# A two-layer graph network on one core: 55 pairs of fp32 units split into fp32r products, a longer ring of high parts, and other loads and last steps

## The chip, the cores and the metric

One core of a Trainium2 chip runs the whole program in one launch. The metric is the device time of that core in microseconds (us); the lower, the better. Sizes: N = 8192 nodes, D = 128 features, and a dense 8192 x 8192 fp32 matrix of 268 MB.

## The reference

```python
def _L0_gnn_ref(X, A_hat, w, W_agg):
    agg = jnp.matmul(jnp.matmul(A_hat, X), W_agg)
    agg = jax.nn.relu(agg)
    s = jax.nn.sigmoid(w)[:, None]
    return s * agg + (1.0 - s) * X

def _L1_gnn_ref(features, adj, weight):
    support = jnp.matmul(features, weight)
    adj_norm = adj / jnp.sum(adj, axis=1, keepdims=True)
    return jax.nn.relu(jnp.matmul(adj_norm, support)) + EPS

x = _layernorm(x + _L0_gnn_ref(x, adj, L0_gnn_w, L0_gnn_W_agg), axis=-1)
x = _layernorm(x + _L1_gnn_ref(x, adj, L1_gnn_weight), axis=-1)
```

Both layers multiply the same matrix `adj` by a tall matrix of 128 columns: first by x, then by z, the normalised result of the first layer.

## The kernel before, in words

**Tiles.** The matrix is cut into 16 row blocks r and 16 column blocks c of 512. A unit is 512 rows of one block by 128 columns (c and a chunk t of four), and is the moving side of a product into a PSUM bank of 128 x 512; the stationary side is a 128 x 128 tile of x or z. A group is a row block by two column blocks: 8 units, 2.1 MB, loaded by 16 DMAs of 128 KB, 8 issued by SP and 8 by ACT (`load_half`), and turned by DVE in four transposes of 128 x 1024 (`turn`).

**Two passes.** `plan` writes the order of the work. Pass one goes through all 16 column blocks of row blocks 0 to 15 (jobs 0 to 15; 64 units each). A unit with c < r is "both": z of block c is there already, so the matrix is used for x and for z at once. These units are split: ACT writes the high part `a_hi` in fp32r (`high`, L430), DVE the low part `a_lo` (`low`, L496), each for a pair of units, and TensorE makes six fp32r products a unit. A unit with c >= r is single: one plain fp32 product with `x_full`, which the profile shows as two MATMUL rows. Pass two (jobs 16 to 31) reads c >= r again for z, in single units. Its sums and the stored partial sums of pass one are added.

**Order.** Each engine has its own program in order of u, the number of a unit. ACT at step u first issues the loads whose buffer is free at u (with a wait on `mul_done`), then `high` for unit u + 5, then `aggregate` for a job that ended at u - 3, then `relu`. DVE turns chunks 20 units ahead (12 in row blocks above 8) and makes `low` for unit u + 4. PE does the dense layer of a job 11 units after its end. The high parts have a ring of NHI = 3 places, so the fourth pair waits until the first is multiplied. Buffers for groups: six up to row block 8 (three of `a_full`, and the second halves of the rooms of x_hi, z_hi and z_lo), three after that, nine in pass two.

**POOL** makes the norm of each row block (`row_block0`, `row_block1`), splits x and z of it into high and low parts, and, ahead of pass two, puts z together in `x_full` (`whole_z`). `x_lo` lies in the same memory as `x_full`, and `x_hi` in that of the load buffer `in_x_hi`.

**Start and end.** SP and ACT load for each group x first (`load_x`, 64 KB each) and then the matrix; ACT does this for the first six groups before all else. The gate weights w come by 16 DMAs of POOL with elements of 4 bytes (L575). ACT takes Exp of them at step 40, DVE finishes the gates at step 48. At the end DVE makes the last norm, with the root taken by POOL (L665), and SP stores it with four DMAs (L353).

## Time and profile before

| | |
|---|---|
| median of 3 runs | 1698.11 us (1697.98 to 1698.39) |
| the profiled execution's own time | 1699.11 us |
| its span in the profile | 1697.3 us |
| PE busy | 1644.8 us |
| DVE busy | 1237.4 us |
| ACT busy | 301.9 us |
| POOL busy | 575.6 us |
| DMA | 428.84 MB, mean 253 GB/s |
| PE's share of the chain that ended last | 89% |

The sum of the prediction is made against the profiled execution; the span leaves out 1.8 us around it. Busy times overlap: engines work side by side, and the chain says whose work the end waited for. PE's rows overlap each other, as products are pipelined, so the rate of PE is read from the distance of starts or from a long piece of the chain and its count.

### The profile page before, as it was taken

How to read it: one execution, taken by the hardware profiler on the slowest of the kernel's cores; microseconds unless marked ns; L12 is line 12 of the kernel's file. 1: busy time of each engine (PE TensorE's matmuls, PEld its weight loads, DVE VectorE, ACT ScalarE, POOL GpSimd, SP SyncE). 2: the span in 40 equal slices, each digit the busy share in tenths (PEclk: the TensorE clock that was granted, in tenths of full speed). 3: DMA queues.
4: the chain of work that ended last, by engine and by line, in shares of the span. 5: the costliest groups of instructions: out<-in, count | busy, mean ns of one | idle time of the engine just before them, and what ended most of it. 6: DMA issues, size and time to landing. Idle time of an engine off the chain costs nothing.

```text
span 1697.3 us, 17205 instructions
## 1 busy us (share of the span) xinstructions
PE 1644.8 (97%) x5312; PEld 984.3 (58%) x5312; DVE 1237.4 (73%) x1085; ACT 301.9 (18%) x401; POOL 575.6 (34%) x922
## 2 busy tenths in 40 slices
PE   5889999999999999999999999999999999999996
PEld 2335545655666676677767787887544444444442
DVE  4587669676779678787878888889867856675761
ACT  0000001111221232232323333343000000000000
POOL 2031341241340403223140414137215545654363
PEclk9989999999999999999999999999999999999998
DMA  9999999999998937887877768669999999999950
GB/s 271 332 338 301 298 274 266 273 249 261 247 241 226 244 98 211 220 222 205 210 219 213 210 179 224 183 184 236 337 337 348 332 349 339 309 342 311 294 161 12
DMA packets 475947, 428.84 MB, mean 253 GB/s; under 512 B 54288, under 2 KB 472976, under 8 KB 475856
## 3 DMA queue, kind: packets, MB, share of 16 engines
q1 hardware_dynamic: 235584, 207.98, 44.7%
q10 hardware_dynamic: 235440, 207.92, 43.8%
q0 software_dynamic: 4832, 11.84, 2.2%
q8 instruction: 43, 0.70, 0.2%
q14 instruction: 48, 0.39, 0.1%
HBM read 419.40 MB, written 8.13 MB: 252 GB/s over the span
## 4 chain that ended last, share of the span: by engine, by line
PE 89%; ACTq 5%; DVE 2%; DMA 1%; issue 1%; POOL 1%; ACT 1%; POOLq 0%
PE sums L359 87%; ACTq L333 4%; PE fin L413 2%; DVE a_lo L496 1%; ACTq L339 1%; DMA in_z_hi<-adj 1%; DMA a_full<-adj 1%; ACT a_hi L430 0%; DVE a_full L491 0%; DVE in_x_hi L491 0%; POOL sq L293 0%; ACT part L444 0%; DMA y_out<-y 0%; POOL y_out L643 0%; ACT agg L440 0%
## 5 line engine op out<-in xcount | busy, mean ns | idle before, releaser
L491 DVE STREAM_TRANSPOSE a_full<-a_full 128x1024 f32<-128x1024 f32 (+1 forms) x464 | 556.1, 1221 | 104.7 <-DMA a_full<-adj 104.5
L359 PE MATMUL sums<-a_full,x_full 128*128 128x512 f32 x1024 | 449.5, 596 | 26.4 <-DVE a_full L491 26.4
L359 PEld LDWEIGHTS sums<-a_full,x_full 128*128 128x128 f32 x1024 | 195.3, 191 | 265.8 <-issue 257.3
L496 DVE TENSOR_TENSOR a_lo<-a_full,a_hi 128x1024 fp32r<-128x1024 f32 x206 | 274.1, 1331 | 102.3 <-ACT a_hi L430 102.1
L430 ACT ACTIVATE a_hi<-a_full 128x1024 fp32r<-128x1024 f32 x206 | 214.1, 1058 | 465.3 <-PE sums L359 319.2
L599 POOL DMA_DIRECT2D partial<-part x15 | 9.9, 658 | 602.7 <-ACT part L444 602.7
L359 PE MATMUL sums<-a_hi,x_lo 128*128 128x512 f32 x480 | 200.0, 417 | 0.0
L359 PE MATMUL sums<-a_hi,x_hi 128*128 128x512 f32 x480 | 190.2, 396 | 0.0
L359 PE MATMUL sums<-a_hi,z_hi 128*128 128x512 f32 x480 | 188.9, 394 | 0.0
L359 PE MATMUL sums<-a_hi,z_lo 128*128 128x512 f32 x480 | 187.4, 390 | 0.0
L359 PE MATMUL sums<-in_z_lo,x_full 128*128 128x512 f32 x400 | 176.8, 592 | 0.9 <-DVE in_z_lo L491 0.9
L359 PE MATMUL sums<-in_z_hi,x_full 128*128 128x512 f32 x392 | 174.2, 592 | 1.4 <-DVE in_z_hi L491 1.4
L359 PE MATMUL sums<-a_lo,z_hi 128*128 128x512 f32 x412 | 165.5, 402 | 3.0 <-DVE a_lo L496 3.0
L359 PE MATMUL sums<-a_lo,x_hi 128*128 128x512 f32 x412 | 164.3, 399 | 0.0
L359 PE MATMUL sums<-in_x_hi,x_full 128*128 128x512 f32 x360 | 161.6, 598 | 0.8 <-DVE in_x_hi L491 0.8
L491 DVE STREAM_TRANSPOSE in_z_hi<-in_z_hi 128x1024 f32<-128x1024 f32 (+1 forms) x112 | 130.1, 1197 | 12.6 <-DMA in_z_hi<-adj 12.4
L491 DVE STREAM_TRANSPOSE in_z_lo<-in_z_lo 128x1024 f32<-128x1024 f32 (+1 forms) x112 | 129.9, 1196 | 7.8 <-DMA in_z_lo<-adj 7.7
L359 PEld LDWEIGHTS sums<-in_z_lo,x_full 128*128 128x128 f32 x400 | 75.5, 190 | 93.8 <-issue 92.4
L491 DVE STREAM_TRANSPOSE in_x_hi<-in_x_hi 128x1024 f32<-128x1024 f32 (+1 forms) x112 | 121.2, 1120 | 10.8 <-DMA in_x_hi<-adj 10.8
L359 PEld LDWEIGHTS sums<-in_z_hi,x_full 128*128 128x128 f32 x392 | 73.6, 190 | 89.4 <-issue 88.1
L359 PEld LDWEIGHTS sums<-in_x_hi,x_full 128*128 128x128 f32 x360 | 68.6, 192 | 84.3 <-issue 83.0
L293 POOL TENSOR_TENSOR sq<-sq 128x128 f32<-128x128 f32 x310 | 102.5, 331 | 24.3
(85 smaller groups left out, 1282.0 us busy)
## 6 DMA issues: line engine op xcount, KB each, us to landing
a_full<-adj SPq DMA_DIRECT2D x920, 128.0 KB, 5.5
a_full<-adj ACTq DMA_DIRECT2D x920, 128.0 KB, 6.3
in_z_hi<-adj SPq DMA_DIRECT2D x216, 128.0 KB, 7.0
in_z_hi<-adj ACTq DMA_DIRECT2D x216, 128.0 KB, 7.8
in_z_lo<-adj SPq DMA_DIRECT2D x216, 128.0 KB, 7.1
in_z_lo<-adj ACTq DMA_DIRECT2D x216, 128.0 KB, 7.7
in_x_hi<-adj SPq DMA_DIRECT2D x184, 128.0 KB, 7.5
in_x_hi<-adj ACTq DMA_DIRECT2D x184, 128.0 KB, 8.1
```

The source lines that it names most:

```text
L293: step(g.tensor_tensor(sq[:, :, 0:half], sq[:, :, 0:half], sq[:, :, half:2 * half], ALU.add))
L333: queue.dma_start(dst.rearrange("p (w k) -> p w k", w=4), src[:, :, at:at + wide_k]).then_inc(chunk_loaded[k][t], 16)
L339: queue.dma_start(x_full[q * Q:(q + 1) * Q, c], x_rows[c // 4, c % 4, q]).then_inc(x_loaded[c], 16)
L359: return nc.tensor.matmul(dst, left, right, start=start, stop=False, skip_group_check=True)
L413: last = nc.tensor.matmul(out_dense(j, t), agg[:, j % 2, t * P:(t + 1) * P], w1[:, :] if second else w0[:, :], start=True, stop=True)
L430: nc.scalar.activation(high_of(pair), pair_of(room(unit.group), unit), ACT.Copy).then_inc(hi_done, 1)
L491: nc.vector.transpose(chunk, chunk).then_inc(turned, 1)
L496: nc.vector.tensor_tensor(pair_of(room(unit.group, low=True), unit), pair_of(room(unit.group), unit), high_of(pair).bitcast(F32), ALU.subtract
L599: pool.dma_start(partial[r], part[:, r % 2, :]).then_inc(part_stored[r % 2], 16)
```

## The change

1. **Splits.** In row blocks 3 to 15 units with c >= r and c odd are split too: chunks t = 0, 1 up to row block 11, all four from 12 on (`split_to`). Such a unit makes three fp32r products in place of a plain fp32 product. POOL splits x of these columns ahead of row blocks 3 and 12 (`ahead`, `split_x`), PE waits for `x_split`. As `x_lo` overwrites `x_full`, POOL puts x together again for its own use (`own_x`).
2. **Ring.** High parts have 5 or 6 places up to row block 14, in rooms that are idle then; `high` runs 8 or 9 units ahead, `low` 6 or 7; at the first pair of a group above row block 8 it is 6 and 5.
3. **Loads.** Five load buffers, not six, up to row block 8 (the x_hi room is now used); per group the matrix is loaded before x.
4. **Gate weights.** w is loaded in rows of 32 floats into `w_turn`, and turned by DVE at step 30.
5. **End.** The last norm is made by DVE alone: bn_stats and bn_aggr, and the root by three steps of Newton from a bit pattern. It no longer waits for POOL's last store. SP and ACT store two quarters each.

```diff
+def split_to(r, c):
+    return 0 if c % 2 == 0 or r < HALF_FROM else UT // 2 if r < ALL_FROM else UT
...
-        self.split = self.both
+        self.split = self.both or (not group.second and t < split_to(group.r, c))
...
+    def hi_slots(g):
+        if g.second or g.r > NB - 2:
+            return [0, 1, 2]
+        if g.r <= UPPER_TO:
+            return [0, 1, 2, 3, 4]
+        return [0, 1, 2, 4, 5, 6] if g.r <= 12 else [0, 1, 2, 5, 6]
...
+        elif big_ring > NHI:
+            hi_ahead, lo_ahead = big_ring + 3, big_ring + 1
+            if group.r > UPPER_TO:
+                hi_ahead = min(hi_ahead, u - group.first + HI_AHEAD + 1)
+                lo_ahead = min(lo_ahead, u - group.first + LO_AHEAD + 1)
+        hi_at.setdefault(u - hi_ahead, []).append(units[u])
+        lo_at.setdefault(u - lo_ahead, []).append(units[u])
...
-    upper = [0, 1, 2, 6, 7, 8]
+    upper = [0, 1, 2, 7, 8]
...
-                if k % 3:
+                if k > NBUF:
                     queue.wait_ge(z_ready, min(taken_over(g)[1], NB - 1))
...
             for g in groups:
+                load_half(sp, g, 0)
                 if g.n < NB // 2:
                     load_x(sp, g, 0)
-                load_half(sp, g, 0)
...
+                if not unit.both and not g.second and t % 2 == 0:
+                    pe.wait_ge(x_split, n_ahead[c, t])
...
-            for u in range(-HI_AHEAD, NU + TAIL):
+            for u in range(NU + TAIL):
...
-                if u + HI_AHEAD in split_at:
-                    high(units[u + HI_AHEAD])
+                for unit in hi_at.get(u, []):
+                    high(unit)
                 if u - SUM_AT in job_ending:
...
+                if u == 30:
+                    dve.wait_ge(w_loaded, 16 * NB)
+                    nc.vector.transpose(w_in.rearrange("p c t -> p (c t)"), w_turn[:, :]
+                                        ).then_inc(w_turned, 1)
...
-            dve.wait_ge(pool_through, 1)
+            dve.wait_ge(last_whole, 1)
             dve.wait_ge(act_done, NJ)
-            add_relu1(nc.vector, step, jobs[-1][1])
...
+            step(nc.vector.scalar_tensor_tensor(v[:, :, :], act_out[:, :, :], OUT_EPS,
+                                                x_full[:, jobs[-1][1]], ALU.add, ALU.add))
...
+                step(nc.vector.bn_stats(stats[:, t, :], v[:, t, :]))
...
+                step(nc.vector.bn_aggr(moments[:, t, :], stats[:, t, :]))
...
+            for _ in range(3):
+                steps_done()
+                step(nc.vector.tensor_tensor(rest, root, root, ALU.mult))
+                steps_done()
+                step(nc.vector.tensor_tensor(rest, rest, half_var, ALU.mult))
+                steps_done()
+                step(nc.vector.scalar_tensor_tensor(root, rest, 1.5, root, ALU.add, ALU.mult))
...
-                    pool.dma_start(w_in[q * Q:(q + 1) * Q, 4 * S:4 * S + 4], w_rows[S, q],
-                                   allow_slow_non_contiguous=True).then_inc(w_loaded, 16)
+                    at, half = q * Q + S % 2 * (Q // 2), S // 2 * Q
+                    pool.dma_start(w_turn[at:at + Q // 2, half:half + Q], w_rows[S, q]
+                                   ).then_inc(w_loaded, 16)
...
+            def split_x(c, a, b):
+                part = slice(a, b)
+                step(g.tensor_tensor(x_hi[:, c, part], x_full[:, c, part], wide_zero[:, part], ALU.add))
+                step(g.tensor_tensor(x_lo[:, c, part], x_full[:, c, part],
+                                     x_hi[:, c, part].bitcast(F32), ALU.subtract))
...
             for j in range(NB - 1):
+                for c, a, b, last in ahead.get(j, []):
+                    pool.wait_ge(mul_done, last + 1)
+                    split_x(c, a, b)
+                    pool.sem_inc(x_split, 1)
                 row_block0(j)
+            own_x(NB - 1)
```

**Where the order moves, first place: PE at the start of row block 3.** The first group there is all single; each row is one product (plain ones are two MATMULs in the profile), and the four `fin` products are the dense layer of row block 2. Before:

```order
L359 MATMUL sums<-a_full,x_full 128x512 x11
L413 MATMUL fin<-w,agg 128x128 x4
L359 MATMUL sums<-a_full,x_full 128x512 x13
L359 MATMUL sums<-in_x_hi,x_full 128x512 x8
L359 MATMUL sums<-in_z_hi,x_full 128x512 x8
```

Now, from the dense layer on:

```order
L439 MATMUL sums<-a_full,x_full 128x512 x3
L495 MATMUL fin<-w,agg 128x128 x4
L439 MATMUL sums<-a_full,x_full 128x512
L439 MATMUL sums<-a_hi,x_lo 128x512
L439 MATMUL sums<-a_hi,x_hi 128x512
L439 MATMUL sums<-a_lo,x_hi 128x512
L439 MATMUL sums<-a_hi,x_lo 128x512
L439 MATMUL sums<-a_hi,x_hi 128x512
L439 MATMUL sums<-a_lo,x_hi 128x512
L439 MATMUL sums<-a_full,x_full 128x512 x6
```

Two of the eight units of the group are made of three products each, six stay plain.

**Second place: ACT from the loads of row block 1 to the first copy of sums.** Before:

```order
L333 DMA in_z_hi<-adj 32x4x256 x7
L476 ACT_TABLE_LOAD
L476 ACTIVATE exp_w<-w_in 128x64 [waits w_loaded]
L333 DMA in_z_lo<-adj 32x4x256 [waits mul_done]
L333 DMA in_z_lo<-adj 32x4x256 x7
L333 DMA a_full<-adj 32x4x256 [waits mul_done]
L333 DMA a_full<-adj 32x4x256 x7
L333 DMA a_full<-adj 32x4x256 [waits mul_done]
L333 DMA a_full<-adj 32x4x256 x7
L440 ACTIVATE agg<-sums 128x512 [waits mul_done]
```

Now:

```order
L407 DMA in_z_lo<-adj 32x4x256 x7
L558 ACTIVATE exp_w<-w_in 128x64 [waits w_turned]
L407 DMA a_full<-adj 32x4x256 [waits mul_done]
L407 DMA a_full<-adj 32x4x256 x7
L407 DMA a_full<-adj 32x4x256 [waits mul_done]
L407 DMA a_full<-adj 32x4x256 x7
L407 DMA a_full<-adj 32x4x256 [waits mul_done]
L407 DMA a_full<-adj 32x4x256 x7
L522 ACTIVATE agg<-sums 128x512 [waits mul_done]
```

Counted from the program's start, Exp stood behind the loads of eleven groups and now behind ten; the copy `agg` stood behind fourteen and now behind thirteen.

**Third place: ACT at the end of row block 10.** The groups ahead are a single one and then one with both. Before:

```order
L430 ACTIVATE a_hi<-a_full 128x1024 [waits mul_done,turned]
L333 DMA a_full<-adj 32x4x256 [waits mul_done]
L333 DMA a_full<-adj 32x4x256 x7
L440 ACTIVATE agg<-sums 128x512 [waits dense_done,mul_done]
L444 ACTIVATE part<-sums 128x512 [waits part_stored0]
L430 ACTIVATE a_hi<-a_full 128x1024 [waits mul_done,turned] x3
```

Now:

```order
L407 DMA a_full<-adj 32x4x256 x7
L512 ACTIVATE z_hi<-a_full 128x1024 [waits mul_done,turned]
L512 ACTIVATE z_lo<-a_full 128x1024 [waits mul_done,turned]
L522 ACTIVATE agg<-sums 128x512 [waits dense_done,mul_done]
L526 ACTIVATE part<-sums 128x512 [waits part_stored0]
L512 ACTIVATE a_hi<-a_full 128x1024 [waits mul_done,turned] x2
```

High parts (here into the rooms of z_hi and z_lo, which belong to the ring) now stand ahead of the two copies of sums, which wait for the end of the row block.

## Rows read from the trace of the kernel before

**Rows 1.** page, part 1: busy time and share of each engine

```profile
PE 1644.8 (97%) x5312; PEld 984.3 (58%) x5312; DVE 1237.4 (73%) x1085; ACT 301.9 (18%) x401; POOL 575.6 (34%) x922
```

**Rows 2.** chain that ended last, in order of time: start, us, engine, tile, count

```profile
286.96 63.52 PE sums L359 x192
...
631.94 0.89 PE fin L413 x8
...
1033.35 0.89 PE fin L413 x8
...
1209.11 54.94 PE sums L359 x128
```

**Rows 3.** page, part 5: groups of DVE and ACT in the splits; busy and mean ns

```profile
L491 DVE STREAM_TRANSPOSE a_full<-a_full 128x1024 f32<-128x1024 f32 (+1 forms) x464 | 556.1, 1221 | 104.7 <-DMA a_full<-adj 104.5
...
L496 DVE TENSOR_TENSOR a_lo<-a_full,a_hi 128x1024 fp32r<-128x1024 f32 x206 | 274.1, 1331 | 102.3 <-ACT a_hi L430 102.1
L430 ACT ACTIVATE a_hi<-a_full 128x1024 fp32r<-128x1024 f32 x206 | 214.1, 1058 | 465.3 <-PE sums L359 319.2
```

**Rows 4.** windows: stretch, us, busy of PE, PEld, DVE, ACT, POOL, granted clock, DMA share, GB/s

```profile
223.00:286.00 63.00, 63.00 (x187) 34.46 (x186) 46.60 (x41) 8.36 (x12) 17.21 (x29) 1.00 1.03 275
...
948.00:1033.00 85.00, 84.64 (x348) 64.30 (x347) 71.16 (x59) 29.82 (x33) 24.75 (x29) 1.00 0.74 203
```

**Rows 5.** timeline of DVE, 581 to 597 us: start, us, engine, line; idle before, releaser

```profile
581.62 2.27 DVE L496 TENSOR_TENSOR a_lo<-a_full,a_hi 128x1024 fp32r<-128x1024 f32 x1
...
584.97 1.18 DVE L496 TENSOR_TENSOR a_lo<-a_full,a_hi 128x1024 fp32r<-128x1024 f32 x1
...
596.66 3.50 DVE L496 TENSOR_TENSOR z_hi<-in_z_hi,a_hi 128x1024 fp32r<-128x1024 f32 x3 [3.71 <-ACT a_hi L430]
```

**Rows 6.** timeline of POOL, 577 to 580 us

```profile
577.07 1.04 POOL L611 TENSOR_TENSOR x_hi<-x_full,zero 128x512 fp32r<-128x512 f32 x1
...
579.54 1.90 POOL L615 TENSOR_TENSOR z_hi<-y,zero 128x512 fp32r<-128x512 f32 x1
```

**Rows 7.** timeline of ACT, a single group and then one with both, 591 us on

```profile
591.72 3.75 ACTq L333 DMA_DIRECT2D a_full<-adj  x8
595.57 2.95 ACT L430 ACTIVATE a_hi<-in_z_hi 128x1024 fp32r<-128x1024 f32 x3 [10.40 <-PE sums L359]
```

**Rows 8.** timeline of ACT and PE, start of row block 10

```profile
701.03 2.95 ACT L430 ACTIVATE a_hi<-a_full 128x1024 fp32r<-128x1024 f32 x3
...
704.33 0.19 PEld L359 LDWEIGHTS sums<-a_lo,z_hi 128*128 128x128 f32 x1 [0.80 <-DVE a_lo L496]
```

**Rows 9.** windows: the start, columns as in rows 4

```profile
5.00:17.00 12.00, 0.00 (x0) 0.00 (x0) 3.74 (x3) 0.00 (x0) 7.15 (x16) 1.00 1.25 198
...
45.00:88.00 43.00, 33.26 (x76) 13.76 (x75) 25.47 (x24) 1.54 (x2) 1.50 (x2) 1.00 1.13 332
...
103.00:110.00 7.00, 7.00 (x17) 3.95 (x18) 5.87 (x5) 1.14 (x4) 0.54 (x1) 0.63 1.11 347
```

**Rows 10.** timeline of PE, its first products

```profile
19.01 22.75 PE L359 MATMUL sums<-a_full,x_full 128*128 128x512 f32 x48 [19.01 <-DVE a_full L491]
```

**Rows 11.** timeline of PE, first dense layer and what is around it

```profile
87.79 8.74 PE L359 MATMUL sums<-a_full,x_full 128*128 128x512 f32 x16 [3.37 <-DVE a_full L491]
...
102.72 2.08 PE L413 MATMUL fin<-w,agg 128*128 128x128 f32 x8 [3.62 <-ACT agg L440]
```

**Rows 12.** timeline of ACT and its queue, 90 to 102 us

```profile
90.04 11.98 ACTq L333 DMA_DIRECT2D a_full<-adj  x16
```

**Rows 13.** timeline of all engines, the end

```profile
1683.52 0.69 DVE L311 TENSOR_TENSOR sq<-act_out,out_eps 128x512 f32<-128x512 f32 x1 [1.36 <-ACT act_out L458]
...
1684.97 0.17 DVE L313 TENSOR_TENSOR v<-x_last,sq 128x4 f32<-128x4 f32 x1
...
1688.59 1.03 POOL L665 TENSOR_TENSOR rstd<-var,minus_half 128x4 f32<-128x4 f32 x1 [8.82 <-DVEq L558]
...
1690.37 1.79 SPq L353 DMA_DIRECT2D y_out<-y  x4
```

More of the change, by code:

```diff
@@ L110, in build @@
     split_at = {u: k for k, u in enumerate(split)}
+    def hi_slots(g):
[4 more added lines that the diff above has]
+        return [0, 1, 2, 4, 5, 6] if g.r <= 12 else [0, 1, 2, 5, 6]
+    hi_place, hi_free, free = [], [], [0] * NROOM
+    for u in split:
+        if units[u].group.r == UPPER_TO + 1:
+            free[5:] = [max(free[k], first_unit[UPPER_TO + 1]) for k in (5, 6)]
+        k = min(hi_slots(units[u].group), key=lambda k: free[k])
+        hi_place.append(k)
+        hi_free.append(free[k])
+        free[k] = u + 2
+    hi_at, lo_at = {}, {}
+    for u in split:
+        group = units[u].group
+        hi_ahead, lo_ahead = HI_AHEAD, LO_AHEAD
+        big_ring = len(hi_slots(group))
+        if group.second:
+            pass
+        elif big_ring > NHI:
[5 more added lines that the diff above has]
+        lo_at.setdefault(u - lo_ahead, []).append(units[u])
     last_use = {unit.c: unit.u for unit in units if unit.group.job == NB - 1}
     z_order = sorted(range(NB - 1), key=lambda c: last_use[c])
+    ahead = {}
+    for r in (HALF_FROM, ALL_FROM):
+        done = {unit.c: unit.u for unit in units if unit.group.job == r - 1}
+        ahead[r - 1] = [(c, split_to(r - 1, c), split_to(r, c), done[c])
+                        for c in sorted(done, key=lambda c: done[c]) if c > r - 1 and c % 2]
+    n_ahead, count = {}, 0
+    for r in sorted(ahead):
+        for c, a, b, _ in ahead[r]:
+            count += 1
+            for t in range(a, b):
+                n_ahead[c, t] = count
     n_first = sum(not g.second for g in groups)
-    upper = [0, 1, 2, 6, 7, 8]
-    in_order = [3, 4, 5] + [(n_first + k) % NBUF for k in range(NBUF)] + [6, 7, 8]
+    upper = [0, 1, 2, 7, 8]
+    rest = None
+    in_order = [3, 4, 5, 0, 1, 2, 6, 7, 8]
     place, before, landed, held = [], [], [], {}
     for g in groups:
+        if g.n == n_first:
+            in_order[3:6] = sorted(range(NBUF), key=lambda k: held[k][-1].n)
         if g.second:
@@ L535, in _ @@
                     turn(g, t)
-                if u + LO_AHEAD in split_at:
-                    low(units[u + LO_AHEAD])
+                for unit in lo_at.get(u, []):
+                    low(unit)
+                if u == 30:
+                    dve.wait_ge(w_loaded, 16 * NB)
+                    nc.vector.transpose(w_in.rearrange("p c t -> p (c t)"), w_turn[:, :]
+                                        ).then_inc(w_turned, 1)
                 if u == 48:
@@ L607, in row_block0 @@
                 step(g.memset(y[:, :, D - 1:D], 1.0))
[L609 to L613 removed]
+                if r < NB - 1 and done < UT:
+                    split_x(r, done, UT)
                 if r < NB - 1:
```

104 lines of the change are left out of this document (72 added, 32 removed).

## The prediction

> **What bounds the kernel now.** Start with the busy times [rows 1]: PE works 1644.8 us of a span of 1697.3 us, DVE 73%, ACT 18%, POOL 34%. So the end is set by PE where it is fed, and by whatever starves it where it isn't. The chain of waits, read in order of time, tells the two apart [rows 2]. From the first dense layer to the last it is one long run of PE pieces. I read two rates from it. In pass two 128 MATMULs, which are 64 single units, take 54.94 us: 0.858 us for a single unit. The piece of 63.52 us holds 96 halves of single products (48 x 0.858 = 41.2 us) and 96 fp32r products: 22.3 / 96 = 0.2325 us each. A split unit for both layers (six) costs 1.395 us.
>
> Then look for what these rates don't explain, in three places. The start: PE begins at 19.01 us [rows 10] and has its first dense layer at 102.72 us [rows 11]. From 19.01 us the 64 + 11 units before it would take 64.4 us, so 19.3 us are lost on the way. The windows show why [rows 9]: DMA moves 332 to 347 GB/s from 45 us on, so loads set the pace, but 198 GB/s from 5 to 17 us. The middle: from the dense layer of row block 8 (631.94 us) to that of 13 (1033.35 us) pass 401.4 us; 100 single units, 220 split units and five dense layers of 0.89 us make 397.2 us. 4.2 us are lost, 0.84 us a block, and the row beside it is a wait of 0.80 us for a low part at the start of a block [rows 8]. The end: DVE's last norm, from 1683.52 us to the stores at 1690.37 us [rows 13].
>
> **Splits.** Pairs by row block 3 to 15: 7, 6, 6, 5, 5, 4, 4, 3, 3, 4, 4, 2, 2. That is 55 pairs or 110 units. Each gives up 0.858 us and takes 3 x 0.2325 = 0.698 us: 110 x 0.161 = **17.7 us**, all on PE's path. It holds only if the parts are ready. DVE gets 55 more low parts of 1.33 us, 73 us in all [rows 3]. By block: row block 3 has 32 transposes of 1.22 us and 13 low parts (6 before), 39.1 + 17.3 = 56.4 us, against 52 x 0.858 + 72 x 0.2325 + 0.89 - 14 x 0.161 = 60.0 us of PE. Row block 13: 39.1 + 30 x 1.33 = 79.0 us against 82.4 us. So DVE stays under PE in every block, with 4 to 6% to spare where it had 26% (46.6 of 63 us) and 16% [rows 4]. ACT gets 55 x 1.06 us, beside its loads. The worst place for both is a single group followed by one with both: ACT first issues eight DMAs (3.75 us), then makes the high part, and DVE's low part is there 6.1 us after the single group began (591.72 us; 596.66 + 1.18 = 597.84 us) [rows 5, 7]. PE needed it after 8 x 0.858 + 4 x 0.2325 = 7.8 us; a half-split group is 0.32 us shorter, so it needs it after 7.5 us. 1.4 us remain. I take nothing off, and keep as bounds 0 and one transpose of 1.2 us that may stand ahead of that low part at each of about 25 such places, of which at most the part above 1.4 us would show.
>
> What DVE can't hide is a clash with POOL. A low part takes 1.18 us alone and 2.27 us beside POOL's work, and a POOL step of 1.04 us takes 1.90 us there [rows 5, 6]. That is 1.09 us for one low part in some places; the mean of 1.33 us over 206 has the present share of them in it. The Trainium skill, SBUF — State Buffer, section "Who interferes with whom", says that a VectorE instruction with two inputs in SBUF and a GpSimd instruction that reads SBUF block each other, whichever began later waiting for the whole of the other; by that rule every added low part in POOL's time pays it, and the trace agrees for the ones shown. What this would make of the time is the first rival.
>
> **Ring.** The wait at the start of row blocks 9 to 13 comes from ACT's order: the high part stands behind the copies of sums, which wait for the row block's end (701.03 us against 704.33 us) [rows 8]. Now it stands ahead of them. I take **4 us** back. The bounds are 0, if the low part is late for another reason, and 4.2 us. Next late there would be the transposes, whose loads have three buffers as before.
>
> **Start.** Two terms. The gate weights: over 12 us DMA moved 198 GB/s, and 332 GB/s later [rows 9]; at the later rate the same bytes take 12 x 198 / 332 = 7.2 us, so up to 4.8 us come back; the lower bound is 0, if the cause is another. I take 4. The order: the copy of the first sums stood on ACT behind the issue of fourteen groups, the last two of them 11.98 us long [rows 12], and PE waited 3.62 us for it [rows 11]; now it stands behind thirteen: 2.1 MB / 332 GB/s = 6.3 us less. Together the first dense layer comes at 102.7 - 4 - 6.3 = 92.4 us. PE's own path allows that: the seventh group's end moves by the first term, and the wait of 3.37 us, in which DVE stood at the gates for Exp [rows 11], goes, as Exp comes one group earlier. Behind the idle times of 3.4 and 3.6 us PE's granted clock was 0.63 from 103 to 110 us [rows 9], that is, partly at 1.2 GHz of 2.4; with shorter gaps I take another 0.7 us. Sum **11 us**; bounds 3 us (the order helps half, the rest is DMA time that is only moved) and 15 us. Loading the matrix before x brings the first product forward from 19 us, but later groups still wait for the same bytes, so I count nothing for it. Five buffers for six: a load is asked for 32 units ahead of its use, 27 us, where it was 40 units; issue takes 3.75 us [rows 7], turning 4 x 1.22 us. I count no cost; the bound is 3 us, should DMA fall behind in row blocks 1 to 3.
>
> **End.** Before: seven steps on DVE, three of them small, POOL's root (1.03 us and two handovers), and the last product: 6.85 us to the stores, and 1.79 us to issue four [rows 13]. Now: three wide steps of 0.69 us, four bn_stats of 128 columns and four bn_aggr, which the trace doesn't show (bounds 0.17 us, the small step, and 0.69 us, the wide one; near the small one, so 1.4 us for eight), and 13 small steps of 0.20 us: 2.1 + 1.4 + 2.6 = 6.1 us. The stores go out by two queues: 0.9 us less. Sum **1.6 us**, with bounds -2.5 and 2.3 us.
>
> **What is added.** POOL's halves of x for seven columns, about 1.2 us each after rows like those in [rows 6], are asked for at unit 196 and can be made from unit 135 on as the columns fall free. It has some 40 us of room in a block of 63 us (17.2 us busy) [rows 4]. PE waits nothing. At the change of passes two more low parts and one more wait for z stand in the queues: 1 us lost.
>
> **Sum.** 17.7 + 4 + 11 + 1.6 - 1 = 33.3 us. The profiled execution's own time is 1699.1 us, which gives 1665.8 us; the median of the runs is 1.0 us below it, so 1665 us.
>
> **Rivals.** *The clash (chance 0.17).* POOL is busy 17.2 us of 63 [rows 4], and low parts and POOL's steps block each other for 1.09 us. If the narrow margin makes PE feel DVE's delays, with 15 of 55 added low parts hit (17.2 / 63) that is 16 us: 1681 us. For it speaks that DVE has only 4% to spare in row block 13. Against it: DVE runs 20 units ahead with its transposes up to row block 8, and the ring now lets low parts run 6 units ahead.
>
> *The start keeps its time (0.12).* DMA is the bound there, and what is issued earlier lands no earlier: 3 us of 11, so 1673 us.
>
> *The end lies on the other side (0.06).* DVE is one queue, and its low part waits for ACT, whose high part waits for DVE's last transpose. If that loop, and not PE, sets the pace of a group, each added pair costs its low part in full: 55 x 1.33 = 73 us against a gain of 33: 1738 us. It turns at 0.6 us a pair. Against it: DVE's low parts come 1.18 us apart where they follow each other, and the margin of 1.4 us above.
>
> *The change does less than it says (0.05).* PE's order shows two of eight units split in the first place. But if a product of a low part with x costs more than the rates read here, up to 0.286 us (a third of the single unit), the 17.7 us vanish: 1683 us.
>
> *More comes back (0.05).* The start falls to PE's own pace, 4 us beyond the 11: 1661 us.
>
> **How the numbers follow.** The forecast, 1665 us, has 0.55; its own range is 1658 to 1673 us. The range reaches to the first, the second and the fourth rival: 1656 to 1684 us; outside lie the third and what I haven't seen. This kernel's measurement can tell about 0.2% (3.4 us) from no change. Faster by more: 0.93, within: 0.01, slower: 0.06.
>
> **What would show it.** Right: about 5422 MATMULs; the first dense layer near 92 us; DVE busy some 70 us more; row block 3 about 2.2 us shorter; no wait for a low part at row blocks 9 to 13; from the last product to the stores 6 us. Wrong: PE waits for low parts of DVE beyond some 5 us in all, waits for POOL's split of x, or fp32r products further apart than 0.2325 us. The prediction falls if row blocks 3 to 14 don't get shorter by the sum of their pairs.

## The result and the profile after

The changed kernel takes 1672.7 us (median of 4 runs, 1671.23 to 1673.58), the kernel before 1698.05 us beside it: a ratio of 0.985 [0.9833, 0.9867], 25.4 us less. The profiled execution took 1673.36 us, its span 1671.5 us. So the time came out just inside the forecast's own range of 1658 to 1673 us, 7.7 us above the forecast of 1665 us: the gain was 25 us where 33 were worked out.

The page of the changed kernel, part 1 and the groups of part 5 that answer to [rows 1, 3]:

```profile
PE 1625.2 (97%) x5422; PEld 1004.0 (60%) x5422; DVE 1294.6 (77%) x1155; ACT 347.1 (21%) x456; POOL 608.4 (36%) x950
...
L574 DVE STREAM_TRANSPOSE a_full<-a_full 128x1024 f32<-128x1024 f32 (+1 forms) x496 | 590.9, 1218 | 50.9 <-DMA a_full<-adj 50.9
L579 DVE TENSOR_TENSOR a_lo<-a_full,a_hi 128x1024 fp32r<-128x1024 f32 x153 | 198.9, 1305 | 66.1 <-ACT a_hi L512 66.0
L512 ACT ACTIVATE a_hi<-a_full 128x1024 fp32r<-128x1024 f32 x153 | 157.7, 1054 | 326.4 <-DVE a_full L574 151.4
```

The 5422 products are the number forecast, and DVE has 57 us more (70 were forecast). The mean of a low part is no longer than before (1305 ns for 153 of the 261; the others have their high parts in other rooms). To see where the time went, the run is cut at its dense layers. This is the chain of waits of the changed kernel, its dense layers of row blocks 0, 2, 3, 10, 11 and 13 to 15 (start, duration, engine, tile, count):

```profile
95.64 1.62 PE fin L495 x8
...
215.41 0.89 PE fin L495 x8
...
275.41 0.89 PE fin L495 x8
...
762.69 0.89 PE fin L495 x8
...
842.13 0.89 PE fin L495 x8
...
1006.10 0.89 PE fin L495 x8
...
1096.60 0.89 PE fin L495 x8
...
1187.50 0.89 PE fin L495 x8
```

The difference of two starts is one row block. This table has them for the kernels told of below, in us; "due" is 0.161 us times the split units that lie between the two dense layers:

| row block | 3 | 4 | 5 | 6 | 7 | 8 | 9 | 10 | 11 | 12 | 13 | 14 | 15 |
|---|---|---|---|---|---|---|---|---|---|---|---|---|---|
| before | 62.33 | 64.41 | 66.61 | 68.75 | 71.16 | 74.94 | 75.93 | 78.24 | 80.15 | 82.47 | 84.62 | 90.49 | 84.11 |
| after | 60.0 | 62.46 | 64.65 | 67.11 | 69.47 | 73.36 | 73.88 | 76.35 | 79.44 | 80.39 | 83.58 | 90.5 | 90.9 |
| e2, no splits | 62.33 | 64.41 | 66.61 | 68.75 | 71.5 | 74.74 | 75.25 | 77.42 | 79.47 | 81.68 | 83.98 | 90.17 | 84.15 |
| e1, last high parts first | 60.0 | 62.47 | 64.65 | 67.1 | 69.66 | 73.36 | 73.88 | 76.36 | 79.53 | 80.49 | 83.34 | 90.5 | 84.45 |
| e2 less e1 | 2.33 | 1.94 | 1.96 | 1.65 | 1.84 | 1.38 | 1.37 | 1.06 | -0.06 | 1.19 | 0.64 | -0.33 | -0.30 |
| due | 2.25 | 1.93 | 1.93 | 1.61 | 1.61 | 1.29 | 1.29 | 0.97 | 1.29 | 1.29 | 1.29 | 0 | 0.64 |

Between the two profiled spans, 1697.3 and 1671.5 us, lie 25.8 us. The first dense layer comes 7.1 us sooner (102.72 and 95.64 us). From it to that of row block 15 pass 1105.2 us before and 1091.9 us now: 13.4 us, where 20.7 were forecast. Pass two gives 0.3 us. From the last dense layer to the end pass 16.5 and 11.4 us: 5.1 us, where 1.6 were forecast. The table shows one row block that became longer, the fifteenth: 84.11 to 90.9 us, though 0.64 us were due.

**The fifteenth row block.** The timeline of the changed kernel there, ACT, its DMA queue, DVE and PE:

```profile
1161.65 5.47 ACTq L407 DMA_DIRECT2D a_full<-adj  x8
...
1167.22 1.06 ACT L512 ACTIVATE a_hi<-a_full 128x1024 fp32r<-128x1024 f32 x1 [8.37 <-issue]
1167.25 6.01 ACTq L407 DMA_DIRECT2D a_full<-adj  x8
...
1168.42 0.47 PE L439 MATMUL sums<-a_hi,x_lo 128*128 128x512 f32 x1 [0.94 <-ACT a_hi L512]
...
1173.36 1.06 ACT L512 ACTIVATE a_hi<-a_full 128x1024 fp32r<-128x1024 f32 x1 [5.08 <-issue]
...
1174.44 1.23 DVE L579 TENSOR_TENSOR a_lo<-a_full,a_hi 128x1024 fp32r<-128x1024 f32 x1 [3.37 <-ACT a_hi L512]
...
1174.56 0.57 PE L439 MATMUL sums<-a_hi,x_lo 128*128 128x512 f32 x1 [3.38 <-ACT a_hi L512]
...
1176.32 0.63 PE L439 MATMUL sums<-a_hi,x_lo 128*128 128x512 f32 x1
1176.74 0.63 PE L439 MATMUL sums<-a_hi,x_hi 128*128 128x512 f32 x1
```

Each of the last two high parts stands behind eight loads of pass two into `a_full`. "issue" as the releaser says that ACT waited for nothing but its own queue. The eight loads take 5.47 and 6.01 us, not the 3.75 us of [rows 7]; DMA moves 342 GB/s in this stretch. PE catches up and waits: 0.94 and 3.38 us for the high parts, 0.85 and 0.17 us for the low parts behind them. After the long wait its products also start 0.42 us apart (the last two rows), not 0.23 us, with a granted clock of 0.55 from 1174.5 to 1177.6 us. These two high parts are new: they belong to column block 15, whose units were plain before, so that no high part came after the loads of pass two.

The Trainium skill, DMA: Bandwidth & Descriptors, section "Issuing engines are not separate DMA queues", says that the time to start a DMA on a sequencer is usually small beside the DMA itself. The trace agrees: one of these eight takes 0.75 us to issue (6.01 / 8), and 10.8 us in the median from issue to landing (ACT's loads of `a_full` from 1160 to 1180 us). But eight of them in a row are 6.01 us of ACT's own time, and a high part of 1.06 us waits behind them.

**The start.** Windows of the changed kernel (columns as in [rows 4]):

```profile
5.00:17.00 12.00, 2.58 (x3) 1.17 (x4) 5.33 (x5) 0.00 (x0) 4.49 (x14) 1.00 1.11 294
45.00:88.00 43.00, 34.99 (x80) 14.60 (x79) 26.95 (x26) 1.54 (x2) 1.49 (x2) 1.00 1.12 323
88.00:98.00 10.00, 6.04 (x19) 3.17 (x18) 7.43 (x7) 0.60 (x1) 0.00 (x0) 0.91 1.11 348
98.00:103.00 5.00, 5.00 (x11) 2.10 (x10) 4.19 (x4) 1.14 (x4) 0.61 (x1) 0.84 1.11 347
```

and its timeline, PE's first products, its waits for x, and the first dense layer:

```profile
14.42 15.59 PE L439 MATMUL sums<-a_full,x_full 128*128 128x512 f32 x32 [14.42 <-DMA x_full<-x]
...
64.76 7.11 PE L439 MATMUL sums<-a_full,x_full 128*128 128x512 f32 x16 [1.11 <-DMA x_full<-x]
73.01 7.11 PE L439 MATMUL sums<-a_full,x_full 128*128 128x512 f32 x16 [1.15 <-DMA x_full<-x]
...
83.91 11.04 ACTq L407 DMA_DIRECT2D a_full<-adj  x13
...
94.99 0.60 ACT L522 ACTIVATE agg<-sums 128x512 f32<-128x512 f32 x1 [17.56 <-issue]
...
95.64 1.62 PE L495 MATMUL fin<-w,agg 128*128 128x128 f32 x8 [3.96 <-ACT agg L522]
```

DMA moves 294 GB/s from 5 to 17 us (198 before). But PE still waits 3.96 us for the copy of the first sums, about what it did in [rows 11]: the copy again stands behind a queue of issues, of 11.04 us now. In the windows around the wait and behind it PE's granted clock is 0.91 and then 0.84, partly at 1.2 GHz of 2.4. And PE now waits for x itself, three times: 14.42 us for its first product, then 1.11 and 1.15 us.

**Row block 11.** The timeline of the changed kernel, DVE, POOL and PE:

```profile
786.71 4.26 DVE L579 TENSOR_TENSOR a_lo<-a_full,a_hi 128x1024 fp32r<-128x1024 f32 x2 [3.54 <-ACT a_hi L512]
...
787.73 2.16 POOL L713 TENSOR_TENSOR x_lo<-x_full,x_hi 128x512 fp32r<-128x512 f32 x1
789.97 1.90 POOL L747 TENSOR_TENSOR z_hi<-y,zero 128x512 fp32r<-128x512 f32 x1
...
800.08 1.23 DVE L579 TENSOR_TENSOR a_lo<-a_full,z_lo 128x1024 fp32r<-128x1024 f32 x1 [1.12 <-ACT z_lo L512]
...
800.20 0.47 PE L439 MATMUL sums<-z_lo,x_lo 128*128 128x512 f32 x1 [0.77 <-ACT z_lo L512]
```

Two low parts take 4.26 us beside POOL's splits, 1.18 us each alone. On the other side POOL's step for x_lo takes 2.16 us (1.30 us where nothing disturbs it, as at 359.02 us), and the one for z_hi 1.90 us (1.04 us alone). DVE's transposes and with them the next high part come later, and ten microseconds on PE waits 0.77 us for it.

**The end.** The timeline of the changed kernel from the last dense layer on, and the wait of SP's queue (second fence) that the span ends with:

```profile
1660.07 1.16 PE L495 MATMUL fin<-w,agg 128*128 128x129 f32 x8 [0.78 <-DVE agg L605]
...
1662.81 0.69 DVE L644 SCALAR_TENSOR_TENSOR v<-act_out,x_full 128x512 f32<-128x512 f32 x1 [1.37 <-ACT act_out L540]
1663.54 0.87 DVE L648 BATCH_NORM_STATS2 stats<-v 128x6 f32<-128x128 f32 x4
1664.44 0.38 DVE L651 BATCH_NORM_AGGREGATE moments<-stats 128x2 f32<-128x6 f32 x4
...
1667.91 0.69 DVE L672 TENSOR_TENSOR agg<-v,last_rstd 128x512 f32<-128x512 f32 x1
1668.63 0.81 SPq L422 DMA_DIRECT2D y_out<-agg  x2
1668.63 0.88 ACTq L422 DMA_DIRECT2D y_out<-agg  x2
```

```profile
SPq L230 <- PEq L230: 0.2, 1, 0.2
```

From the first step to the stores pass 5.82 us (6.85 before), and from the stores to the end of the span 2.87 us, where it was 6.93 us (1690.37 to 1697.3 us).

### The profile page after: what moved, and what is told of

It reads as the page before. It is cut to its first block, busy times and chain, and to the rows that moved or that the text cites. A ratio compares the mean times of both kernels' runs of the same rounds, so it can differ in the third digit from the quotient of the medians.

```text
span 1671.5 us, 17693 instructions
## 1 busy us (share of the span) xinstructions
PE 1625.2 (97%) x5422; PEld 1004.0 (60%) x5422; DVE 1294.6 (77%) x1155; ACT 347.1 (21%) x456; POOL 608.4 (36%) x950
## 4 chain that ended last, share of the span: by engine, by line
PE 90%; ACTq 4%; DVE 2%; DMA 2%; ACT 0%; issue 0%; DVEq 0%
PE sums L439 89%; ACTq L407 4%; PE fin L495 2%; ACTq L413 1%; DVE a_lo L579 1%; DMA in_z_hi<-adj 1%; DMA in_z_lo<-adj 1%; DVE a_full L574 1%; DMA a_full<-adj 0%; DVE in_x_hi L574 0%; ACT a_hi L512 0%; DVE in_z_hi L574 0%; ACT z_lo L512 0%; DVE in_z_lo L574 0%; ACT act_out L540 0%
## 5 line engine op out<-in xcount | busy, mean ns | idle before, releaser
L574 DVE STREAM_TRANSPOSE a_full<-a_full 128x1024 f32<-128x1024 f32 (+1 forms) x496 | 590.9, 1218 | 50.9 <-DMA a_full<-adj 50.9
L579 DVE TENSOR_TENSOR a_lo<-a_full,a_hi 128x1024 fp32r<-128x1024 f32 x153 | 198.9, 1305 | 66.1 <-ACT a_hi L512 66.0
L512 ACT ACTIVATE a_hi<-a_full 128x1024 fp32r<-128x1024 f32 x153 | 157.7, 1054 | 326.4 <-DVE a_full L574 151.4
L439 PE MATMUL sums<-a_lo,x_hi 128*128 128x512 f32 x504 | 202.0, 401 | 1.0 <-DVE a_lo L579 1.0
L439 PE MATMUL sums<-a_hi,x_lo 128*128 128x512 f32 x362 | 159.9, 442 | 4.3 <-ACT a_hi L512 4.3
L574 DVE STREAM_TRANSPOSE in_z_hi<-in_z_hi 128x1024 f32<-128x1024 f32 (+1 forms) x120 | 140.1, 1199 | 14.5 <-DMA in_z_hi<-adj 14.3
L439 PE MATMUL sums<-a_hi,x_hi 128*128 128x512 f32 x362 | 143.5, 396 | 0.0
L439 PEld LDWEIGHTS sums<-in_z_hi,x_full 128*128 128x128 f32 x364 | 68.1, 190 | 82.7 <-issue 77.5
L439 PE MATMUL sums<-a_hi,z_hi 128*128 128x512 f32 x298 | 116.9, 392 | 0.0
L439 PE MATMUL sums<-a_hi,z_lo 128*128 128x512 f32 x298 | 116.5, 391 | 0.0
L439 PEld LDWEIGHTS sums<-a_lo,x_hi 128*128 128x128 f32 x504 | 94.9, 188 | 23.2 <-DVE a_lo L579 2.2
L439 PE MATMUL sums<-in_x_hi,x_full 128*128 128x512 f32 x216 | 96.1, 593 | 0.0
```

Of the source, the lines that this page charges most:

```text
L439: return nc.tensor.matmul(dst, left, right, start=start, stop=False, skip_group_check=True)
L512: nc.scalar.activation(high_of(pair), pair_of(room(unit.group), unit), ACT.Copy).then_inc(hi_done, 1)
L574: nc.vector.transpose(chunk, chunk).then_inc(turned, 1)
L579: nc.vector.tensor_tensor(pair_of(room(unit.group, low=True), unit), pair_of(room(unit.group), unit), high_of(pair).bitcast(F32), ALU.subtract
```

## Experiments

Each kernel starts from the changed one, or from e8 where that is said. Times are medians, ratios go against the kernel before in the same job (1697.56 to 1697.72 us). The kernel before has medians of 1697.56 to 1698.05 us in the four jobs, but single executions scatter more, above all at the start. The changed kernel, e1, e2, e5, e6 and e12 run the same program in row blocks 0 and 1, and yet their dense layer of row block 0 comes between 94.61 and 95.64 us and that of row block 1 between 153.26 and 155.89 us. So a difference of 2 us, in one profile or in medians of four runs, is at the edge of what can be told.

**e1: the last high parts ahead of the loads of pass two.** The two groups of loads go behind the last two high parts, 2 and 3 units later.

```diff
+        if at in (ends[NB - 1] - 8, ends[NB - 1] - 7) and place[g.n] < NBUF:
+            at = ends[NB - 1] - 5
         loads_at.setdefault(at, []).append(g)
```

> The changed kernel, with ACT's half of the loads of two groups of pass two put behind the last two high parts of row block 15, which stood behind them. Theory (the 7.4 us by which row block 15 became longer instead of shorter are PE waiting for two high parts that stand on ACT behind load issues of 5.5 and 6.0 us): the time from the dense layer of row block 14 to that of 15 falls from 90.9 us to about 84.5 us and the kernel from 1672.7 to about 1666.5 us. Rival (saturated DMA, or POOL's z, holds this place back whatever ACT does): 1672.7 us within 1 us, and another wait ends there.

1664.09 us (1663.07 to 1666.85), ratio 0.9806 [0.9793, 0.982]: 8.6 us less than after. (The two profiled executions differ by 6.5 us only; that of e1 was the slowest of its four runs, 2.8 us above their median.) In its chain row block 15 takes 84.45 us, 6.45 us less; the timeline shows ACT's high part ahead of the loads:

```profile
1096.26 0.89 PE fin L497 x8
1180.71 1.16 PE fin L497 x8
```

```profile
1164.55 1.06 ACT L514 ACTIVATE a_hi<-a_full 128x1024 fp32r<-128x1024 f32 x1 [1.75 <-PE sums L441]
1164.58 15.39 ACTq L409 DMA_DIRECT2D a_full<-adj  x24
```

So the order of ACT's queue cost 6.4 us here, and the loads that came later (24 issues of 15.39 us in a row) cost nothing that shows. Of the 6.4 us 4.7 are PE's waits (5.34 us in the changed kernel, 0.65 us for a low part in e1); most of the rest is the lower clock behind the longest of them. In all kernels with the splits and the order of the changed one row block 15 takes 90.9 to 92.6 us (after, e3, e4, e5, e6, e7, e12), in all with this edit 84.1 to 84.5 us (e1, e8 to e11). So the cost lies between 6.4 and 8.5 us, and the changed kernel's own profile has the least of it.

**e2: no splits.** Everything else stays.

```diff
-    return 0 if c % 2 == 0 or r < HALF_FROM else UT // 2 if r < ALL_FROM else UT
+    return 0
...
-                        for c in sorted(done, key=lambda c: done[c]) if c > r - 1 and c % 2]
+                        for c in sorted(done, key=lambda c: done[c]) if c > r - 1 and c % 2 and split_to(r, c)]
```

> The changed kernel with none of the 55 pairs split; ring, loads, gate weights and end as changed. Theory (each unit gives 0.161 us, 17.7 us in all, of which row block 15 gives back 7.4 us and clashes at row blocks 11 to 14 about 2 us): 1672.7 + 8.3 = about 1681 us. Rival (splits were worth little anywhere, as DVE and POOL stand in each other's way): below 1677 us.

1682.03 us (1681.63 to 1682.29), 0.9909 [0.9896, 0.9923]. The splits are read against e1 and not against after, as e2 has no late high parts that the loads of pass two could hold up: its row block 15 takes 84.15 us. They give 17.9 us by the medians, and 15.0 us from the first dense layer to that of row block 15 (1100.54 and 1085.57 us), where e1's slow profiled execution may hide a part. The table gives it by row block: 3 to 10 give all that was due and a bit more, 12 gives 1.19 of 1.29 us; 11, 13, 14 and 15 together give nothing where 3.2 us were due. (Row blocks 13 and 14 scatter: 82.7 to 83.6 us and 90.2 or 90.5 us between kernels whose work there is the same. So the difference says little of these two.) Against before, e2 shows in these row blocks what the ring gives without splits: row blocks 9 to 14 are shorter by 0.68, 0.82, 0.68, 0.79, 0.64 and 0.32 us, 3.9 us in all.

**e3: gate weights by elements of 4 bytes again.** The transpose on DVE goes, and Exp waits for the loads themselves.

```diff
-                    pool.dma_start(w_turn[at:at + Q // 2, half:half + Q], w_rows[S, q]
-                                   ).then_inc(w_loaded, 16)
+                    pool.dma_start(w_in[q * Q:(q + 1) * Q, 4 * S:4 * S + 4], w_rows[S, q],
+                                   allow_slow_non_contiguous=True).then_inc(w_loaded, 16)
```

> The changed kernel with the gate weights loaded by elements of 4 bytes as before, without the transpose. Theory (they slowed all loads in the first 17 us: 198 GB/s before, 294 GB/s in the changed kernel): DMA at about 200 GB/s again from 5 to 17 us, first dense layer 3.9 us later (95.6 to 99.5 us), kernel 1676.5 us. Rival (the low rate came from the queues' start or from x): first dense layer within 1 us of 95.6 us, 1672.7 us.

1674.83 us (1673.44 to 1675.1), 0.9865 [0.9852, 0.9879]: 2.1 us more than after. The first dense layer is at 97.15 us, not 95.64, and DMA moves 188 GB/s from 5 to 17 us. The small elements do hold DMA up, but of the 3.8 us that the difference makes at the later rate (12 x 106 / 332) about half comes back to PE (1.5 us at the first dense layer, 2.1 us in the medians). PE's first product starts at 17.11 us, not 14.42.

**e4: x ahead of the matrix again.** `load_x` stands ahead of `load_half` in SP's and in ACT's program, at the start and later.

```diff
-                load_half(sp, g, 0)
                 if g.n < NB // 2:
                     load_x(sp, g, 0)
+                load_half(sp, g, 0)
```

> The changed kernel with x loaded ahead of the matrix in each group as before. Theory (the same bytes must land before a group can be multiplied, so their order is worth nothing): first dense layer within 0.7 us of 95.6 us, kernel 1672.7 us. Rival (PE now waits for x at 14.4, 64.8 and 73.0 us, so matrix first costs something): 1 to 2 us faster. Rival (matrix first lets DVE turn earlier): 2 us slower or more.

1670.89 us (1669.17 to 1672.94), 0.9844 [0.9831, 0.9858]: 1.8 us less than after, with ranges that overlap. The first dense layer comes at 93.61 us, 2.0 us sooner (1.0 us sooner than in any kernel with the start of the changed one), though the first product is later (15.40 us). PE's waits for x are gone, but in their place it waits 1.14 and 1.80 us for turned matrix tiles; e1, whose loads are those of the changed kernel, waits 1.21 and 1.17 us for such tiles there and not for x. So the order seems worth 1 to 2 us, and that waits for x are the reason isn't shown.

**e5: the last stores by SP alone.**

```diff
-            for q in (2 * half, 2 * half + 1):
+            for q in range(4):
...
-            store_last(act, 1)
```

> The changed kernel with all four last stores on SP. From the start of the last stores to the end of the span passed 6.9 us before and 2.9 us in the changed kernel, 4.0 us, where I had counted 0.9 us. Theory (only the issue of two more stores): 0.9 us more, 1673.6 us. Rival (the stores by one queue end late for a reason of their own): 4 us from the first store on as before, 1676.7 us.

1673.86 us (1672.49 to 1674.69), 0.9857 [0.9842, 0.9871]: 1.2 us more by the medians, within their scatter; from the stores to the end pass 3.5 us (1669.38 to 1672.9), 0.65 us more than after. The second queue is worth about that, not the 4 us by which this last stretch became shorter.

**e6: the norm of before at the end.** DVE's two reductions and POOL's root again, behind POOL's last store; the stores stay on two queues.

```diff
-            dve.wait_ge(last_whole, 1)
+            dve.wait_ge(pool_through, 1)
...
+            def root_by_pool(step):
+                dve.sem_inc(last_var, 1)
+                dve.wait_ge(last_root, 1)
+            norm(nc.vector, full, y[:, :, :], root_by_pool).then_inc(last_y, 1)
...
+            pool.wait_ge(last_var, 1)
+            g.tensor_tensor(rstd[:, :], var[:, :], minus_half[:, :], ALU.pow).then_inc(last_root, 1)
```

> The changed kernel with the old last norm (DVE in ten steps, root by POOL, DVE waits for POOL's last store ahead of it), but stores on SP and ACT. Theory (DVE's chain from the last copy to the stores was 6.85 us and is 5.8 us): 1.0 us more, 1673.7 us. Rival (POOL, which stayed in the chain to the end, is what made the end late by 3 us): 6.9 us from the stores to the end stay away only here, 1676.7 us.

1678.5 us (1676.7 to 1682.38), 0.9892 [0.9876, 0.9909]: 5.8 us more than after. DVE's steps take 6.85 us again, 1.0 us more. The rest is behind the stores (1666.63 us): the span ends 8.3 us later. POOL's root in the timeline, and the wait of SP's queue:

```profile
1664.84 1.03 POOL L784 TENSOR_TENSOR rstd<-var,minus_half 128x4 f32<-128x4 f32 x1 [8.78 <-DVEq L652]
```

```profile
SPq L230 <- PEq L230: 5.5, 1, 5.5
```

SP's queue waits 5.5 us for PE's queue at the end of the program, 0.2 us in the changed kernel. One thing that differs is that POOL had work shortly before. That is tried by itself in e12.

**e7: the first dense layer 8 units later.** The layer of row block 0 comes 19 units behind its end, its relu 22.

```diff
-                if u - DENSE_AT in job_ending:
+                if u - DENSE_AT in job_ending and job_ending[u - DENSE_AT]:
                     dense_layer(job_ending[u - DENSE_AT])
+                if u == ends[0] + DENSE_AT + 8:
+                    dense_layer(0)
...
-                if u - RELU_AT in job_ending:
+                if u - RELU_AT in job_ending and job_ending[u - RELU_AT]:
                     relu(job_ending[u - RELU_AT])
+                if u == ends[0] + RELU_AT + 8:
+                    relu(0)
```

> The changed kernel with the dense layer of row block 0 put 19 units after its end, not 11, and its relu 22, not 14. Theory (PE waits 3.3 to 4.0 us there for a copy of the sums that stands on ACT behind the load issues of thirteen groups, and its clock is lower for some us after it): the wait goes, row block 1 ends 4 to 5 us earlier, kernel 1668.2 us. Rival (loads bound PE there too, so PE only waits elsewhere): 1672 us or more.

1668.6 us (1667.49 to 1670.04), 0.9827 [0.9812, 0.9842]: 4.1 us less than after. The dense layer of row block 1 starts at 151.62 us, not 155.57. PE's windows of e7 across the same place show no idle time and the full clock:

```profile
88.00:98.00 10.00, 10.00 (x25) 4.47 (x24) 7.35 (x7) 0.60 (x1) 0.00 (x0) 1.00 1.11 346
98.00:103.00 5.00, 5.00 (x19) 2.63 (x18) 4.18 (x4) 0.00 (x0) 0.00 (x0) 1.00 1.11 345
```

So that wait was on the path and not paid back by DMA's pace, and ACT's issue queue, not the DMA rate, set the first dense layer.

**e8: e1, e4 and e7 together.**

> The changed kernel with three edits together: loads of pass two behind the last high parts (8.6 us alone), x ahead of the matrix (1.8 us alone), dense layer of row block 0 eight units later (4 us if the theory of that run holds). They lie in different places, so they should add: 1672.7 - 14.4 = 1658.3 us. Rival (the two at the start share one bound): 1660 to 1662 us.

1660.8 us (1659.53 to 1661.92), 0.978 [0.9766, 0.9795]: the fastest kernel that computes everything, 11.9 us below the changed kernel and 37 us below before. The three gains by themselves add up to 14.5 us. The time falls where the rival has it, but its reason, a part that the two edits at the start share, isn't shown. The dense layer of row block 1 comes at 150.82 us, 4.75 us before that of after, where e7 had 3.95 and e4 2.06. But e9 to e11, with the same start, have it at 149.52 to 150.05 us, which is about the sum of the two. And 2.1 of e1's 8.6 us are in its medians only.

**e9: half splits from row block 12 on too** (from e8; six pairs, 12 units, fewer).

```diff
-HALF_FROM, ALL_FROM = 3, 12
+HALF_FROM, ALL_FROM = 3, 99
...
-    for r in (HALF_FROM, ALL_FROM):
+    for r in (HALF_FROM,):
```

> The kernel of e8_all with chunks t = 0, 1 only split in row blocks 12 to 15 as well (six pairs fewer). With all 55 pairs the blocks from the dense layer of row block 10 to that of 15 gained 1.1 us over the kernel without splits, where 28 units at 0.161 us are 4.5 us. Theory (there DVE and POOL hold each other up, and each further pair brings nothing): within 0.7 us of e8_all, 1660.8 us, or faster. Rival (the pairs there give their 0.161 us a unit, and the loss has another place): 12 x 0.161 = 1.9 us slower, 1662.7 us.

1661.37 us (1660.72 to 1661.82), 0.9787 [0.9773, 0.9802]. Row blocks 11 to 15 take 418.67 us, not 417.43: 1.2 us for six pairs that would be worth 1.9. Row block 12, which scatters least (80.36 to 80.54 us in the kernels with all pairs and the longer ring), takes 81.2 us: 0.8 us more, where 0.64 us were due. So late pairs do give something; how much they give in row blocks 13 to 15 is lost in the scatter, as are the 0.6 us in the medians.

**e10: no norm on POOL in row blocks 10 to 14** (from e8). This leaves out the normalising of these row blocks, so POOL is idle more; what is stored for them isn't the norm's result.

```diff
-                step(norm(g, step, y[:, :, :], inv_root))
+                if not 10 <= j <= 14:
+                    step(norm(g, step, y[:, :, :], inv_root))
```

> The kernel of e8_all without the norms of row blocks 10 to 14 (their output is not computed; POOL's steps there fall from 17 to about 7 us a block). Theory (low parts of 2.1 to 2.3 us beside POOL's steps make PE wait in row blocks 11 and 13 to 15): low parts come back to 1.2 us in most places, and the blocks from the dense layer of row block 10 to that of 15 get 2.5 to 3.4 us shorter, 1657.8 us. Rival (the order on ACT or the loads hold them up): within 0.7 us of e8_all.

1659.21 us (1658.65 to 1662.25), 0.9779 [0.9764, 0.9793]: 1.6 us less than e8. Row block 11 takes 78.15 us where e8 has 79.56: the 1.3 us that were due come back there, and only there (row blocks 12 to 15 together are the same, 337.9 and 337.9 us). The trace shows why: the two low parts that took 4.26 us take 2.36 us (780.92 us), and PE waits for no part in this row block. So the clash explains row block 11, and not 13 to 15.

**e11: three places for high parts again** (from e8), with the leads of before.

```diff
-        if g.second or g.r > NB - 2:
-            return [0, 1, 2]
+        return [0, 1, 2]
```

> The kernel of e8_all with three places for high parts, and high and low parts 5 and 4 units ahead, in all row blocks. Theory (the longer ring gives 0.8 us a block from 9 to 13 by its order ahead of the copies of sums, and the splits of single groups need no more than three places): 4 us slower, 1665 us. Rival (with splits in single groups the short ring makes PE wait at each change to a group with both): 10 us slower or more, 1671 us.

1672.91 us (1672.13 to 1674.33), 0.9858 [0.9842, 0.9875]: 12.1 us more than e8. The ring is worth three times what it was in the kernel before. PEld's waits for low parts, in e11 and then in e8 (total us, times, longest):

```profile
PEld sums L440 <- DVE a_lo L584: 16.4, 18, 1.7
```

```profile
PEld sums L441 <- DVE a_lo L585: 3.9, 6, 1.7
```

Row block 12 loses most: 84.95 us, 80.4 in e8.

**e12: one small POOL step behind the last one of DVE.** Nothing reads it.

```diff
+            pool.wait_ge(last_y, 1)
+            g.tensor_tensor(rstd[:, :], var[:, :], minus_half[:, :], ALU.pow)
```

> The changed kernel with one more small step on POOL (a root of 128 x 4 values that nobody reads) after the last norm, beside the last stores. With POOL in the last norm the end came 5.8 us later than in the changed kernel, of which DVE's longer chain is 1.0 us. Theory (the program's end waits some us for POOL if POOL had work shortly before): 3 to 5 us slower, 1676 to 1678 us. Rival (the wait comes from the handover within the norm): within 0.7 us of 1672.7 us.

1680.9 us (1677.4 to 1681.17), 0.9898 [0.9883, 0.9913]: 8.2 us more than after, and more than the 3 to 5 us expected. The last dense layer (1660.51 us) and the stores (1669.07 us) are 0.4 us later than in the changed kernel. The step, and the wait of SP's queue:

```profile
1669.20 1.03 POOL L805 TENSOR_TENSOR rstd<-var,minus_half 128x4 f32<-128x4 f32 x1 [9.47 <-DVE agg L672]
```

```profile
SPq L230 <- PEq L230: 7.4, 1, 7.4
```

The step is over at 1670.23 us, and the span ends at 1679.2 us: 10.1 us behind the stores, not 2.87. From the end of POOL's step to the end of the span pass 9.0 us, as in e6 (1665.87 to 1674.9 us); in the kernel before it is 7.7 us (1689.62 to 1697.3 us). In e6 and e12 the end keeps its distance from POOL's step, and not from the stores.

## Why the prediction was right, and where it wasn't

**What bounds the kernel: right.** PE was the bound before and is now (97% busy), and the two rates held: row blocks 3 to 6 became shorter by 2.33, 1.95, 1.96 and 1.64 us where 2.25, 1.93, 1.93 and 1.61 were due. Row blocks 3 to 14 together became 18.9 us shorter, more than the 16.8 us of their pairs, as the ring is in them too; row block 11 alone fell well short. The waits for a low part at the start of row blocks 9 to 13, 0.80 us each before, are gone. In the whole kernel the loads of weights wait 5.2 us for low parts of DVE, at the bound that the prediction named as a sign of being wrong; it was 7.2 us before.

**Splits, 17.7 us: 15.0 measured in the profiles, 17.9 in the medians (e2, e1).** The medians show no loss; the profiles do, and part of theirs may be e1's slow execution. The term is right from row block 3 to 10. In 11, 13, 14 and 15 3.3 us are missing, and 0.6 us more than due came in 3 to 10. The first rival, the clash of DVE and POOL, is real in one row block (e10: 1.4 us) and not the 16 us that it gave. The rule of the Trainium skill that the prediction named (SBUF — State Buffer, "Who interferes with whom") agrees with the rows of row block 11, where both sides take 1.7 to 1.8 times their time; but almost none of that reached PE. What is missing in 13 to 15, some 1.9 us, stays open. In row block 13 it may be scatter, as e8 has 82.71 us there, 1.27 us below e2; in 15 it is 0.6 to 0.9 us in every kernel with e1's order. POOL isn't it (e10), and e9 only shows that the late pairs give part of their value.

**Ring, 4 us: 3.9 measured (e2 against before).** Right, but incomplete: with the splits it is worth 12.1 us (e11). That DVE hides the added low parts, with a margin of 1.4 us, holds only with the ring. Both terms were worked out as if they stood alone; without the ring the splits would keep some 15.0 + 3.9 - 12.1 = 7 us, an estimate from these runs and not run by itself.

**Start, 11 us: 7.1 measured.** The gate weights gave 1.5 to 2.1 us where I took 4 (e3). The order of the loads, x behind the matrix, was counted at nothing and seems to cost 1 to 2 us (e4), though the first product did come 4.6 us sooner. What is left for one group fewer ahead of the copy, and for all else at the start, is 7.1 - 2.1 + 1.8 = 6.8 us, where 6.3 and 0.7 were forecast; it is a difference, and no run has it by itself. The wait of 3.6 us for the copy was still there (3.96 us), as the products and the queue moved forward together; it could be had (e7, 4.1 us). "PE waits nothing" for the split of x held: no wait for it is in the profile.

**Change of passes, 1 us lost: 6.4 measured by e1 against after, and up to 0.9 more that belongs to the splits there.** This is the step that failed; other kernels with the same order lose up to 8.5 us there. Its 5.4 us too few are most of the 7.7 us that the forecast missed. I counted "two more low parts and one more wait for z", and not what ACT's queue holds between the last high parts: 16 loads of pass two, behind which, in the kernel before, stood no high part that PE needed. The order of ACT's program shows them, and [rows 9] show what DMA moves when it is full. With the loads behind the high parts row block 15 takes 84.45 us, 0.3 us more than before.

**End, 1.6 us: 5.1 measured.** The DVE steps take 5.82 us, 6.1 were forecast: bn_stats 0.22 us and bn_aggr 0.1 us each, near the small step as taken. The second queue for the stores gives 0.65 us (e5; 0.9 forecast). What I hadn't seen is the time behind the stores: 6.93 us before, 2.87 us now. e6 brings it back by POOL's root, and e12 by a POOL step alone. These 4.1 us came with a change that was made for another reason, and no term of the prediction stands for them.

**Sum.** Between the profiled spans: splits 15.0 (17.7 forecast), ring and what else differs between before and e2 in the row blocks 4.7, of it 0.95 in row block 1 (4 forecast), start 7.1 (11), change of passes -6.3 (-1), end 5.1 (1.6), pass two 0.3 (0): 25.8 us against 33.3. The misses are 11.9 us down and 4.5 us up, and they partly cancel: the time lies nearer to the forecast than its terms do. That is luck. Without the part of the end that only POOL explains (4.1 us less the 0.65 us of the stores) it would have been about 1676 us, an estimate from e5 and the profiles, outside the forecast's own range. The other rivals: "the start keeps its time" (3 us of 11) has the time that was measured, 1673 us, but not the reason, as the start gave 7.1 us; the loop of DVE and ACT didn't set the pace; the splits were worth most of their price.

## What to carry to other kernels

When work is added to an engine that also issues DMAs, look at each place where the new work lands in that engine's program, the last one above all: what is issued between two of its steps costs what issuing costs in that place, and here that was up to 6.0 us for eight DMAs, not 3.75 us. Two changes that each look small, such as a longer ring and more work through it, are to be costed together, since one may be what hides the other. And look behind the last store: here one late POOL step lengthened the end of the program by more than the step takes.
